# Low parts of the first weights moved from TensorE's products to two vector engines, with fillers on TensorE and four final stores

## The chip, the cores and the metric

One core of a Trainium2 chip runs the kernel in one launch. The metric is device time in microseconds (us). Before the change three runs took 244.52, 245.28 and 245.83 us; the median is 245.28 us. TensorE does the products, VectorE (DVE), ScalarE (ACT) and GpSimd (POOL) the elementwise work, and SyncE (SP) issues nearly all transfers.

## The reference

`x` is (32, 128, 128): 32 batches, 128 positions, 128 features. Cut to what matters:

```python
n1 = layernorm(x)
x  = x + tanh(g_xattn) * einsum('bsd,sod->bso', n1, ctx_1024[itok])   # one 128x128 matrix per position
xt = layernorm(x)
shared = relu(xt @ sW1 + sb1) @ sW2 + sb2
probs  = softmax(xt @ router_W + router_b)            # 15 experts
cw     = the 3 largest of probs, the rest 0
routed = sum_e cw[e] * (relu(xt @ eW1[e] + eb1[e]) @ eW2[e] + eb2[e])
return x + tanh(g_ffn) * (shared + routed)
```

Every expert is computed for every token and weighted by its gate, which is zero for 12 of the 15.

## The kernel before

The 4096 tokens are worked in 8 chunks of 512 (16 positions by 32 batches). In each chunk 16 "units" (the shared network and 15 experts) run through two layers. To keep the precision of f32 on the faster fp32r products, each operand is split in a high part (the value rounded to fp32r) and a low part (the value less its high part), and each layer of a unit is three 128x512 products: high by high, high by low, low by high (`first`, `second`). The second layer runs five units behind the first (`LAG`).

So the 16 weight matrices of the first layer (`w1`) and the 16 of the second (`w2`) need `w1_hi`, `w1_lo`, `w2_hi`, `w2_lo` once, at the start. ScalarE makes the high parts by a copy with a change of type (`hi_w1`, `hi_w2`). The low parts come from three places. Units 0 to 7 of `w1_lo` are made on TensorE by `sum_lo_w1`: a product of the identity with `w1_raw` and one of a negated identity with `w1_hi` into the same bank; ScalarE then copies the bank to `w1_lo` (`copy_lo_w1`). Units 8 to 15 of `w1_lo`, in pairs, and units 0 to 5 of `w2_lo` are subtractions on GpSimd (`lo_w1`, `lo_w2` of that block). The rest of `w2_lo` is subtracted on VectorE (`lo_w2` of that block) at steps 6, 8 and 12 of chunk 0.

The order on each engine is written out by hand; semaphores join the engines. The start goes: transposes of the 32 context matrices on TensorE (L481), their copies, the picking of 16 of them for chunk 0 (`picked_dve`, `picked_act`), the product of chunk 0 with them, here called the crossing (`cross_first`, L514), mean and variance of the result (`stats_first`, VectorE), the power -1/2 (`rsqrt_first`, GpSimd), the normalised values (`norm_first`, VectorE), their transposes (`transpose_first`, TensorE), high and low parts (`hi_first`, `lo_first`), the router's products, softmax and the top three (VectorE), the gates, and the first experts. For chunk 1 SyncE gathers 16 matrices by 16 transfers (L292) before TensorE can do `cross(1)` (L534). `add_cross`, `stats2_of`, `means2` (VectorE), `rsqrt2` (GpSimd), `norm2` (ScalarE) and `transpose_xn2` (L554) then bring chunk 1 to the first layer. `keep_awake(n, bank)` issues n transposes of the identity whose result nobody reads; they are called fillers below. Low parts of the hidden values are made for some units by VectorE and for the rest by GpSimd (both called `low`).

`w1_raw` lies in the place of the last chunks of `x`, so SyncE loads those chunks only after all `w1_lo` parts are made. At the end the last chunk's result is made in two halves (L1328), and each half is stored by two transfers from SyncE and two from ScalarE.

Of the kernel before, what the change touches and what calls it, by code (L numbers as in the profile page):

```python
# [15 lines left out]
def gated_moe_block(nc, x, itok, ctx_w, g_xattn, g_ffn, router_W, router_b, sW1, sb1, sW2, sb2,  # L16
# [89 lines left out]
    with ctx:  # L106
# [6 lines left out]
        def sem(name):  # L113
# [9 lines left out]
        neg_ident = sb("neg_ident", [P, P], F32R)  # L123
# [72 lines left out]
        (ident_made, neg_ident_made, zeros_set, fillers_set, selector_made, idx_step, idx_ready, router_padded, router_split,  # L196
         scales_ready) = (sem(n) for n in
            ("ident_made", "neg_ident_made", "zeros_set", "fillers_set", "selector_made", "idx_step", "idx_ready", "router_padded",
             "router_split", "scales_ready"))
        (ctx_transposed, ctx_copied_act, ctx_copied_dve, picked_act, picked_dve, w1_hi_made, w2_hi_made, w1_lo_summed, w1_lo_act,  # L200
         w1_lo_pool, w2_lo_dve, w2_lo_pool) = (sem(n) for n in
            ("ctx_transposed", "ctx_copied_act", "ctx_copied_dve", "picked_act", "picked_dve", "w1_hi_made", "w2_hi_made",
             "w1_lo_summed", "w1_lo_act", "w1_lo_pool", "w2_lo_dve", "w2_lo_pool"))
# [74 lines left out]
        def _(sp):  # L278
# [66 lines left out]
            sp.wait_ge(w1_lo_act, len(W1_LO_PE))  # L345
# [25 lines left out]
            sp.wait_ge(out_stored[1], 16 * Q * (NCHUNK // 2 + 1))  # L371

        @block.gpsimd
        def _(pool):
# [7 lines left out]
            pool.tensor_scalar(neg_ident[:, :], ident[:, :], -1.0, None, ALU.mult).then_inc(neg_ident_made, 1)  # L382
# [88 lines left out]
        def _(pe):  # L471
# [124 lines left out]
            def first(c, u):  # L596
# [23 lines left out]
            def first_two():  # L620
# [7 lines left out]
                for u in range(2):  # L628
                    pe.wait_ge(w1_lo_act, 1)
# [84 lines left out]
            W1_LO_BANK = [z[3], att_bank]  # L714

            def sum_lo_w1(n):

                a, b = W1_LO_PE[n]
                if n == 0:
                    pe.wait_ge(w1_loaded[0], 32)  # L720
                    pe.wait_ge(neg_ident_made, 1)
                else:
                    pe.wait_ge(first_added, 1)
                nc.tensor.matmul(W1_LO_BANK[n][:, :], ident[:, :], w1_raw[:, a:b, :].rearrange("p e h -> p (e h)"),
                                 start=True, stop=False)
                pe.wait_ge(w1_hi_made, n + 1)
                nc.tensor.matmul(W1_LO_BANK[n][:, :], neg_ident[:, :], w1_hi[:, a:b, :].rearrange("p e h -> p (e h)"),
                                 start=False, stop=True).then_inc(w1_lo_summed, 1)

# [68 lines left out]
        def _(act):  # L798
# [167 lines left out]
            copy_lo_w1(1)  # L966
# [387 lines left out]
```

## Time and profile before

| | us |
|---|---|
| median of three runs | 245.28 |
| lowest, highest | 244.52, 245.83 |
| the profiled execution's own time | 243.44 |
| its span on the core | 241.6 |
| TensorE busy | 230.8 |
| VectorE busy | 179.3 |
| GpSimd busy | 161.5 |
| ScalarE busy | 139.6 |

Start times in a timeline count from the start of the span. Matmuls are pipelined, so a row's duration overlaps with the next row; the distance from start to start is what TensorE spends. "Idle before" names the engine or transfer that ended a wait. The chain of waits goes back from the last instruction to whatever released each step.

### The profile page before, as it was taken

Reading aid. Unit: us, or ns where it says so; the run is one execution under the profiler, and the core shown is the slowest. Engines: PE = TensorE matmul, PEld = TensorE weight load, DVE = VectorE, ACT = ScalarE, POOL = GpSimd, SP = SyncE. Lnnn points to the kernel's source line nnn. Section 1 sums busy time; section 2 is a strip of 40 time slices with the busy share of each in tenths; the row PEclk is TensorE's granted clock in tenths of the full one; section 3 lists DMA queues with packets and bytes.
Section 4 is the critical chain, followed back from the end, with each engine's and each line's share of the span. In section 5 each row is a group of like instructions: output and inputs, shape, how many; then the busy total and the mean of one; then the engine's idle time right before and its main releaser. Section 6 shows DMA issues by size and latency. Waiting matters only on the chain.

```text
span 241.6 us, 4806 instructions
## 1 busy us (share of the span) xinstructions
PE 230.8 (96%) x1343; PEld 187.3 (78%) x1343; DVE 179.3 (74%) x528; ACT 139.6 (58%) x268; POOL 161.5 (67%) x178
## 2 busy tenths in 40 slices
PE   7879999899999999999999999999999999999992
PEld 7737688678778887888788888888788878887881
DVE  3578798986789587976797788857797597845561
ACT  1486957565945883569437762677356645554431
POOL 3223766778985867696758866796469754897840
PEclk9999999999999999999999999999999999999999
DMA  6993398429873499449925952495019701790101
GB/s 185 275 329 111 110 351 266 121 77 361 253 250 90 160 359 338 123 117 393 346 72 194 422 166 65 107 403 196 3 49 341 310 3 50 289 362 0 46 1 43
DMA packets 30684, 46.74 MB, mean 193 GB/s; under 512 B 4393, under 2 KB 23114, under 8 KB 28610
## 3 DMA queue, kind: packets, MB, share of 16 engines
q1 hardware_dynamic: 30080, 46.17, 56.4%
q10 hardware_dynamic: 578, 0.26, 0.4%
q8 instruction: 11, 0.18, 0.3%
q14 instruction: 15, 0.12, 0.2%
HBM read 36.73 MB, written 2.34 MB: 162 GB/s over the span
## 4 chain that ended last, share of the span: by engine, by line
PE 78%; DMA 6%; DVE 5%; ACT 4%; issue 3%; POOL 2%; SPq 1%; DVEq 0%; POOLq 0%; ACTq 0%
PE z L616 11%; PE y_bank L648 11%; PE y_bank L646 11%; PE y_bank L647 11%; PE z L618 10%; PE z L617 10%; DMA gates_all<-in_ctx 3%; DMA gates_all<-gates_scratch 2%; PE att_bank L534 2%; DVE t_all L1198 2%; PE flip_bank L554 1%; PE flip_bank L496 1%; PE small_bank L678 1%; ACT xn L822 1%; PE att_bank L592 1%
## 5 line engine op out<-in xcount | busy, mean ns | idle before, releaser
L443 POOL TENSOR_TENSOR t_lo<-t_all,t_hi 128x512 fp32r<-128x512 f32 x97 | 127.2, 1324 | 45.1 <-ACT t_hi L912 44.8
L912 ACT ACTIVATE t_hi<-t_all 128x512 fp32r<-128x512 f32 x128 | 79.0, 627 | 67.3 <-DVE t_all L1198 65.9
L1198 DVE SCALAR_TENSOR_TENSOR t_all<-z,neg_b1T,gates_all 128x512 f32<-128x512 f32 x120 | 87.8, 743 | 34.3 <-PE z L618 27.2
L616 PE MATMUL z<-x_hi,w_hi 128*128 128x512 f32 x126 | 53.0, 420 | 0.2 <-ACT t_all L902 0.2
L646 PE MATMUL y_bank<-t_hi,w_hi 128*128 128x512 f32 x128 | 50.2, 392 | 0.0
L648 PE MATMUL y_bank<-t_lo,w_hi 128*128 128x512 f32 x128 | 50.1, 391 | 0.0
L647 PE MATMUL y_bank<-t_hi,w_lo 128*128 128x512 f32 x128 | 49.9, 390 | 0.0
L618 PE MATMUL z<-x_hi,w_lo 128*128 128x512 f32 x126 | 49.4, 392 | 0.0
L617 PE MATMUL z<-x_lo,w_hi 128*128 128x512 f32 x126 | 49.2, 390 | 0.0
L1207 DVE TENSOR_TENSOR t_lo<-t_all,t_hi 128x512 fp32r<-128x512 f32 x31 | 26.1, 842 | 5.7 <-ACT t_hi L912 5.7
L646 PEld LDWEIGHTS y_bank<-t_hi,w_hi 128*128 128x128 f32 x128 | 24.0, 188 | 5.4 <-ACT gates_all L887 0.3
L648 PEld LDWEIGHTS y_bank<-t_lo,w_hi 128*128 128x128 f32 x128 | 24.0, 188 | 5.3
L647 PEld LDWEIGHTS y_bank<-t_hi,w_lo 128*128 128x128 f32 x128 | 24.1, 188 | 5.3
L616 PEld LDWEIGHTS z<-x_hi,w_hi 128*128 128x128 f32 x126 | 23.7, 188 | 5.3 <-issue 2.0
L618 PEld LDWEIGHTS z<-x_hi,w_lo 128*128 128x128 f32 x126 | 23.7, 188 | 5.2
L617 PEld LDWEIGHTS z<-x_lo,w_hi 128*128 128x128 f32 x126 | 23.8, 189 | 3.4
L822 ACT ACTIVATE xn<-x_sb,shift,rstd 128x128 f32<-128x128 f32 x28 | 12.2, 483 | 6.0 <-POOL shift L424 5.8
L810 ACT ACTIVATE xn<-x_sb,shift,rstd 128x128 f32<-128x128 f32 x28 | 12.1, 483 | 1.4 <-POOL shift L404 1.4
L397 POOL TENSOR_TENSOR rstd<-var_eps,minus_half 128x4 f32<-128x4 f32 x8 | 8.7, 1083 | 0.7
L1025 DVE BATCH_NORM_STATS2 bn<-x_sb 128x6 f32<-128x128 f32 x32 | 6.9, 278 | 1.9 <-DMA x_sb<-in_x 1.9
L882 ACT ACTIVATE y_sb<-y_bank 128x512 f32<-128x512 f32 x7 | 4.2, 594 | 6.1 <-PE y_bank L648 6.1
L420 POOL TENSOR_TENSOR rstd<-var_eps,minus_half 128x4 f32<-128x4 f32 x7 | 7.3, 1038 | 0.6
(165 smaller groups left out, 260.4 us busy)
## 6 DMA issues: line engine op xcount, KB each, us to landing
gates_all<-gates_scratch SPq DMA_DIRECT2D x16, 1024.0 KB, 7.1
ctx_of_pos<-ctxT SPq DMA_DIRECT2D x112, 64.0 KB, 2.7
gates_all<-gates_scratch SPq DMA_DIRECT2D x14, 512.0 KB, 5.0
gates_all<-gates_scratch SPq DMA_DIRECT2D x8, 768.0 KB, 8.8
x_sb<-in_x SPq DMA_DIRECT2D x30, 64.0 KB, 2.1
out_dram<-out_sb SPq DMA_DIRECT2D x28, 64.0 KB, 1.7
gates_all<-in_ctx SPq DMA_DIRECT2D x3, 512.0 KB, 6.4
gates_all<-in_ctx SPq DMA_DIRECT2D x2, 256.0 KB, 7.9
```

The source lines that it names most:

```text
L443: pool.tensor_tensor(t_lo[n][:, :], t[n], t_hi[n][:, :].bitcast(F32), ALU.subtract).then_inc(t_lo_made_pool, 1)
L616: nc.tensor.matmul(zu, w1_hi[:, u, :], x2_hi[p][:, :], start=True, stop=False)
L617: nc.tensor.matmul(zu, w1_hi[:, u, :], x2_lo[p][:, :], start=False, stop=False)
L618: nc.tensor.matmul(zu, w1_lo[:, u, :], x2_hi[p][:, :], start=False, stop=True).then_inc(z_done, 1)
L646: nc.tensor.matmul(y_bank[:, :], w2_hi[:, u, :], t_hi[n][:, :], start=c == 0 and u == 0, stop=False)
L647: nc.tensor.matmul(y_bank[:, :], w2_lo[:, u, :], t_hi[n][:, :], start=False, stop=False)
L648: mm = nc.tensor.matmul(y_bank[:, :], w2_hi[:, u, :], t_lo[n][:, :], start=False, stop=ends)
L810: last = nc.scalar.activation(xn[:, i, :], x_sb[:, m, :], ACT.Identity, bias=shift1[:, m:m + 1], scale=rstd1[:, m:m + 1])
L822: last = nc.scalar.activation(xn2[:, i, :], x_sb[:, c * TILES + i, :], ACT.Identity, bias=shift2[:, i:i + 1], scale=rstd2[:, i:i + 1])
L912: nc.scalar.activation(t_hi[n][:, :], t[n], ACT.Copy).then_inc(t_hi_made, 1)
L1198: nc.vector.scalar_tensor_tensor(t[n], z[u % Z_BANKS][:, :], neg_b1T[:, u:u + 1], gates_all[:, u - 1, :], ALU.max, ALU.mult).then_inc(t_re ...
L1207: nc.vector.tensor_tensor(t_lo[n][:, :], t[n], t_hi[n][:, :].bitcast(F32), ALU.subtract).then_inc(t_lo_made_dve, 1)
```

## The change

Low parts of `w1`: GpSimd now subtracts units 0 to 11 in six pairs and VectorE subtracts units 12 to 15 in one piece, at step 4 of chunk 0. `sum_lo_w1`, `copy_lo_w1` and the negated identity are gone. Of `w2_lo` GpSimd keeps units 0 to 3 in two pairs, and VectorE does units 4 to 15 in three pieces of four. TensorE gets 12 fillers ahead of the crossing, and 5 and 7 fillers where the products were. On ScalarE the second half of `copy_x1` now stands ahead of `hi_w1(4, 8)`. The last chunk is stored by four transfers of 64 KB when both halves are ready, in place of eight of 32 KB.

```diff
-    W1_LO_PE = [(0, 4), (4, 8)]
-    W1_LO_POOL = [(8, 10), (10, 12), (12, 14), (14, 16)]
-    W2_LO_POOL = [(0, 2), (2, 4), (4, 6)]
-    W2_LO_DVE = [(6, 8), (8, 12), (12, 16)]
+    W1_LO_POOL = [(0, 2), (2, 4), (4, 6), (6, 8), (8, 10), (10, 12)]
+    W1_LO_DVE = [(12, 16)]
+    W2_LO_POOL = [(0, 2), (2, 4)]
+    W2_LO_DVE = [(4, 8), (8, 12), (12, 16)]
...
@@ SyncE
-            sp.wait_ge(w1_lo_act, len(W1_LO_PE))
+            sp.wait_ge(w1_lo_dve, len(W1_LO_DVE))
             sp.wait_ge(w1_lo_pool, len(W1_LO_POOL))
...
-            for half in range(2):
-                sp.wait_ge(out_ready, LAST + half + 1)
-                store_tiles(sp, LAST, 2 * half, 2, range(0, 2))
+            sp.wait_ge(out_ready, LAST + 2)
+            store_tiles(sp, LAST, 0, TILES, range(0, 2))
...
@@ GpSimd
-            pool.tensor_scalar(neg_ident[:, :], ident[:, :], -1.0, None, ALU.mult).then_inc(neg_ident_made, 1)
...
-                pool.wait_ge(w1_hi_made, 3)
+                pool.wait_ge(w1_hi_made, 1 + a // 4 if a < 8 else 3)
...
             pool.wait_ge(first_normed, 2)
-            lo_w1(0)
+            for n in range(0, 3):
+                lo_w1(n)
             rsqrt1(1)
             pool.wait_ge(gates_done, 1)
+            lo_w1(3)
             lo_w2(0)
-            lo_w1(1)
             lo_w2(1)
-            lo_w1(2)
-            lo_w2(2)
-            lo_w1(3)
+            lo_w1(4)
+            lo_w1(5)
...
@@ TensorE
+            keep_awake(12, y_bank)
             cross_first(0)
             cross_first(1)
-            sum_lo_w1(0)
+            keep_awake(5, z[3])
             pe.wait_ge(biases_loaded, 64)
             nc.tensor.transpose(BIAS_BANK[:, 0:NE], b1rows[:, :], ident[0:NE, 0:NE]).then_inc(biases_transposed, 1)
-            keep_awake(2, z[1])
-            sum_lo_w1(1)
+            keep_awake(7, z[3])
             transpose_first(0)
...
@@ ScalarE
             hi_w1(0, 4)
             copy_x1(0)
+            copy_x1(1)
             hi_w1(4, 8)
-            copy_x1(1)
-            copy_lo_w1(0)
             hi_first(0)
             hi_first(1)
             hi_w1(8, 16)
-            copy_lo_w1(1)
...
@@ VectorE
+            def lo_w1(n):
+                a, b = W1_LO_DVE[n]
+                dve.wait_ge(w1_hi_made, 3)
+                nc.vector.tensor_tensor(w1_lo[:, a:b, :], w1_raw[:, a:b, :], w1_hi[:, a:b, :].bitcast(F32),
+                                        ALU.subtract).then_inc(w1_lo_dve, 1)
...
+                    if c == 0 and u == 4:
+                        lo_w1(0)
                     if c == 0 and u == 6:
                         lo_w2(0)
```

TensorE at the crossing, before: L514 is the crossing, L724 and L727 the products of `sum_lo_w1`, L712 the fillers, L542 `transpose_first`.

```order
L481 MATMUL z<-ident,gates_all 128x128 x8
L514 MATMUL att_bank<-ctx_of_pos,xnT 32x128 x8
L514 MATMUL small_bank<-ctx_of_pos,xnT 32x128 x8
L724 MATMUL z<-x_sb,ident 128x512
L727 MATMUL z<-w_hi,neg_ident 128x512
L744 MATMUL z<-ident,b1rows 128x16
L712 MATMUL z<-ident 128x128 x2
L724 MATMUL att_bank<-x_sb,ident 128x512
L727 MATMUL att_bank<-w_hi,neg_ident 128x512
L542 MATMUL flip_bank<-ident,xn 128x128 x2
L712 MATMUL z<-ident 128x128 x5
L542 MATMUL y_bank<-ident,xn 128x128 x2
```

TensorE at the same place now (L709 fillers, L511 the crossing, L539 `transpose_first`):

```order
L478 MATMUL z<-ident,gates_all 128x128 x8
L709 MATMUL y_bank<-ident 128x128 x12
L511 MATMUL att_bank<-ctx_of_pos,xnT 32x128 x8
L511 MATMUL small_bank<-ctx_of_pos,xnT 32x128 x8
L709 MATMUL z<-ident 128x128 x5
L726 MATMUL z<-ident,b1rows 128x16
L709 MATMUL z<-ident 128x128 x7
L539 MATMUL flip_bank<-ident,xn 128x128 x2
L709 MATMUL z<-ident 128x128 x5
L539 MATMUL y_bank<-ident,xn 128x128 x2
L709 MATMUL z<-ident 128x128 x3
```

The four products are gone from between the crossing and `transpose_first`, and 12 fillers stand ahead of the crossing.

GpSimd between the first normalisation and the first low part of hidden values, before (L429 is `lo_w1`, L435 `lo_w2`, L394 to L404 `rsqrt1(1)`, L443 `low`):

```order
L429 TENSOR_TENSOR w_lo<-x_sb,w_hi 128x256
L394 TENSOR_SCALAR var_eps<-mean_var 128x4
L397 TENSOR_TENSOR rstd<-var_eps,minus_half 128x4
L400 TENSOR_SCALAR neg_mean<-mean_var 128x4
L404 TENSOR_TENSOR shift<-neg_mean,rstd 128x4
L435 TENSOR_TENSOR w_lo<-w_raw,w_hi 128x256
L429 TENSOR_TENSOR w_lo<-x_sb,w_hi 128x256
L435 TENSOR_TENSOR w_lo<-w_raw,w_hi 128x256
L429 TENSOR_TENSOR w_lo<-x_sb,w_hi 128x256
L435 TENSOR_TENSOR w_lo<-w_raw,w_hi 128x256
L429 TENSOR_TENSOR w_lo<-x_sb,w_hi 128x256
L443 TENSOR_TENSOR t_lo<-t_all,t_hi 128x512 x2
```

GpSimd there now (L426 is `lo_w1`, L432 `lo_w2`, L391 to L401 `rsqrt1(1)`):

```order
L426 TENSOR_TENSOR w_lo<-x_sb,w_hi 128x256 x3
L391 TENSOR_SCALAR var_eps<-mean_var 128x4
L394 TENSOR_TENSOR rstd<-var_eps,minus_half 128x4
L397 TENSOR_SCALAR neg_mean<-mean_var 128x4
L401 TENSOR_TENSOR shift<-neg_mean,rstd 128x4
L426 TENSOR_TENSOR w_lo<-x_sb,w_hi 128x256
L432 TENSOR_TENSOR w_lo<-w_raw,w_hi 128x256 x2
L426 TENSOR_TENSOR w_lo<-x_sb,w_hi 128x256 x2
L440 TENSOR_TENSOR t_lo<-t_all,t_hi 128x512 x2
```

Three subtractions instead of one stand ahead of `rsqrt1(1)`, and five instead of six between it and the first `low`.

VectorE in steps 4 to 6 of chunk 0, before (L1097 `stats2_of(1)`, L1104 `means2(1)`, L1207 `low`, L1213 `lo_w2`):

```order
L1097 BN_STATS bn<-x_sb 128x6 x2
L1198 SCALAR_TENSOR_TENSOR t_all<-z,neg_b1T,gates_all 128x512
L1207 TENSOR_TENSOR t_lo<-t_all,t_hi 128x512
L1097 BN_STATS bn<-x_sb 128x6 x2
L1104 BN_AGGR mean_var<-bn 128x2 x4
L1198 SCALAR_TENSOR_TENSOR t_all<-z,neg_b1T,gates_all 128x512
L1207 TENSOR_TENSOR t_lo<-t_all,t_hi 128x512
L1025 BN_STATS bn<-x_sb 128x6 x4
L1198 SCALAR_TENSOR_TENSOR t_all<-z,neg_b1T,gates_all 128x512
L1207 TENSOR_TENSOR t_lo<-t_all,t_hi 128x512
L1213 TENSOR_TENSOR w_lo<-w_raw,w_hi 128x256
```

VectorE there now (L1185 is the new `lo_w1`, L1069 `stats2_of(1)`, L1076 `means2(1)`, L1191 `lo_w2`):

```order
L1069 BN_STATS bn<-x_sb 128x6 x2
L1170 SCALAR_TENSOR_TENSOR t_all<-z,neg_b1T,gates_all 128x512
L1179 TENSOR_TENSOR t_lo<-t_all,t_hi 128x512
L1185 TENSOR_TENSOR w_lo<-x_sb,w_hi 128x512
L1069 BN_STATS bn<-x_sb 128x6 x2
L1076 BN_AGGR mean_var<-bn 128x2 x4
L1170 SCALAR_TENSOR_TENSOR t_all<-z,neg_b1T,gates_all 128x512
L1179 TENSOR_TENSOR t_lo<-t_all,t_hi 128x512
L997 BN_STATS bn<-x_sb 128x6 x4
L1170 SCALAR_TENSOR_TENSOR t_all<-z,neg_b1T,gates_all 128x512
L1179 TENSOR_TENSOR t_lo<-t_all,t_hi 128x512
L1191 TENSOR_TENSOR w_lo<-w_raw,w_hi 128x512
```

One 128x512 subtraction has come in ahead of the second half of `stats2_of(1)`, and the first `lo_w2` has doubled in size.

## Rows read from the trace of the kernel before

**Rows 1.** The page: busy time, granted clock in 40 slices.

```profile
PE 230.8 (96%) x1343; PEld 187.3 (78%) x1343; DVE 179.3 (74%) x528; ACT 139.6 (58%) x268; POOL 161.5 (67%) x178
...
PEclk9999999999999999999999999999999999999999
```

**Rows 2.** Waits of TensorE: engine, line, tile, releaser: total us, times, longest.

```profile
PE flip_bank L554 <- ACT xn L822: 1.0, 2, 0.6
...
PE flip_bank L592 <- DVE gates_tok L1171: 0.6, 1, 0.6
...
PE small_bank L534 <- DMA ctx_of_pos<-ctxT: 0.3, 1, 0.3
```

**Rows 3.** Timeline of TensorE, 8 to 30 us: start, us, engine, line, operation.

```profile
14.29 0.97 PE L514 MATMUL att_bank<-ctx_of_pos,xnT 128*32 128x128 f32 x16 [1.51 <-DVE ctx_of_pos L1250]
...
15.98 1.12 PE L724 MATMUL z<-x_sb,ident 128*128 128x512 f32 x2
...
18.79 0.38 PE L542 MATMUL flip_bank<-ident,xn 128*128 128x128 f32 x2
19.01 0.71 PE L712 MATMUL z<-ident 128*128 128x128 f32 x5
19.55 0.38 PE L542 MATMUL y_bank<-ident,xn 128*128 128x128 f32 x2
...
28.31 1.08 PE L534 MATMUL small_bank<-ctx_of_pos,xnT 128*32 128x128 f32 x32 [0.33 <-DMA ctx_of_pos<-ctxT]
```

**Rows 4.** TensorE's weight loads of the fillers: ns min/median/max.

```profile
L712 PEld LDWEIGHTS y_bank<-ident x29: 138/226/229, 1.5 to 26.7; 128*128 128x128 f32 x29
...
L712 PEld LDWEIGHTS z<-ident x10: 138/141/142, 17.4 to 19.9; 128*128 128x128 f32 x10
```

**Rows 5.** Timeline of VectorE, 14 to 46 us.

```profile
17.53 0.34 DVE L1068 TENSOR_SCALAR xn<-x_sb,mean_var,rstd 128x128 f32<-128x128 f32 x1
18.21 0.60 DVE L1068 TENSOR_SCALAR xn<-x_sb,mean_var,rstd 128x128 f32<-128x128 f32 x2 [0.33 <-POOL rstd L410]
...
18.93 0.18 DVE L1263 TENSOR_TENSOR router_parts<-router_w,router_parts 128x16 fp32r<-128x16 f32 x1
...
20.39 0.42 DVE L1075 TENSOR_TENSOR x_lo<-y_bank,x_hi 128x256 fp32r<-128x256 f32 x1 [0.34 <-ACT x_hi L844]
...
28.89 1.18 DVE L1207 TENSOR_TENSOR t_lo<-t_all,t_hi 128x512 fp32r<-128x512 f32 x1
...
33.01 0.67 DVE L1207 TENSOR_TENSOR t_lo<-t_all,t_hi 128x512 fp32r<-128x512 f32 x1
...
37.68 0.42 DVE L1213 TENSOR_TENSOR w_lo<-w_raw,w_hi 128x256 fp32r<-128x256 f32 x1
```

**Rows 6.** Timeline of GpSimd, 0 to 60 us.

```profile
17.42 0.75 POOL L410 TENSOR_TENSOR rstd<-var_eps,minus_half 128x2 f32<-128x2 f32 x1 [0.18 <-DVE var_eps L1060]
21.44 0.74 POOL L429 TENSOR_TENSOR w_lo<-x_sb,w_hi 128x256 fp32r<-128x256 f32 x1 [3.27 <-ACT w_hi L922]
22.25 0.23 POOL L394 TENSOR_SCALAR var_eps<-mean_var 128x4 f32<-128x4 f32 x1
...
46.57 1.29 POOL L443 TENSOR_TENSOR t_lo<-t_all,t_hi 128x512 fp32r<-128x512 f32 x1 [0.99 <-ACT t_hi L912]
```

**Rows 7.** Timeline of GpSimd, 24 to 32 us.

```profile
25.32 0.73 POOL L435 TENSOR_TENSOR w_lo<-w_raw,w_hi 128x256 fp32r<-128x256 f32 x1 [1.04 <-DVE gates_tok L1171]
...
28.77 0.74 POOL L429 TENSOR_TENSOR w_lo<-x_sb,w_hi 128x256 fp32r<-128x256 f32 x1
```

**Rows 8.** The chain of waits, 29 to 52 us: start, us, what.

```profile
46.68 1.28 DVE gates_tok L1164
```

**Rows 9.** Timeline of SyncE, 0 to 62 us.

```profile
15.80 11.11 SPq L292 DMA_DIRECT2D ctx_of_pos<-ctxT  x16
```

**Rows 10.** Timeline of the end, all engines.

```profile
238.01 0.47 DVE L1328 SCALAR_TENSOR_TENSOR out_sb<-flip_bank,scales,x_sb 128x256 f32<-128x256 f32 x1
238.13 1.80 ACTq L275 DMA_DIRECT2D out_dram<-out_sb  x4
```

More of the change, by code:

```diff
@@ L194, in gated_moe_block @@
         out_stored = [sem(f"out_stored{p}") for p in range(2)]
-        (ident_made, neg_ident_made, zeros_set, fillers_set, selector_made, idx_step, idx_ready, router_padded, router_split,
+        (ident_made, zeros_set, fillers_set, selector_made, idx_step, idx_ready, router_padded, router_split,
          scales_ready) = (sem(n) for n in
-            ("ident_made", "neg_ident_made", "zeros_set", "fillers_set", "selector_made", "idx_step", "idx_ready", "router_padded",
+            ("ident_made", "zeros_set", "fillers_set", "selector_made", "idx_step", "idx_ready", "router_padded",
              "router_split", "scales_ready"))
-        (ctx_transposed, ctx_copied_act, ctx_copied_dve, picked_act, picked_dve, w1_hi_made, w2_hi_made, w1_lo_summed, w1_lo_act,
-         w1_lo_pool, w2_lo_dve, w2_lo_pool) = (sem(n) for n in
+        (ctx_transposed, ctx_copied_act, ctx_copied_dve, picked_act, picked_dve, w1_hi_made, w2_hi_made, w1_lo_dve, w1_lo_pool,
+         w2_lo_dve, w2_lo_pool) = (sem(n) for n in
             ("ctx_transposed", "ctx_copied_act", "ctx_copied_dve", "picked_act", "picked_dve", "w1_hi_made", "w2_hi_made",
-             "w1_lo_summed", "w1_lo_act", "w1_lo_pool", "w2_lo_dve", "w2_lo_pool"))
+             "w1_lo_dve", "w1_lo_pool", "w2_lo_dve", "w2_lo_pool"))
         (biases_transposed, biases_copied, off_summed, off_hi, off_parts, off_transposed, off_ready) = (
@@ L433, in lo_w2 @@
                 a, b = W2_LO_POOL[n]
-                pool.wait_ge(w2_hi_made, 1 + a // 4)
+                pool.wait_ge(w2_hi_made, 1)
                 pool.tensor_tensor(w2_lo[:, a:b, :], w2_raw[:, a:b, :], w2_hi[:, a:b, :].bitcast(F32),
@@ L606, in first @@
                         pe.wait_ge(w1_lo_pool, piece(W1_LO_POOL, u) + 1)
-                    if u == 4:
-                        pe.wait_ge(w1_lo_act, 2)
+                    if u in (a for a, b in W1_LO_DVE):
+                        pe.wait_ge(w1_lo_dve, piece(W1_LO_DVE, u) + 1)
                 if u == Z_BANKS:
@@ L628, in first_two @@
                 for u in range(2):
-                    pe.wait_ge(w1_lo_act, 1)
+                    pe.wait_ge(w1_lo_pool, 1)
                     nc.tensor.matmul(z[u][:, :], w1_hi[:, u, :], x2_lo[0][:, :], start=False, stop=False)
@@ L712, in keep_awake @@
                     nc.tensor.transpose(bank[:, 0:P], ident[:, :], ident[:, :])
[L714 to L728, printed above, removed]
             pe.wait_ge(ident_made, 2)
@@ L739, in _ @@
                 transpose_ctx(m)
+            keep_awake(12, y_bank)
             cross_first(0)
             cross_first(1)
-            sum_lo_w1(0)
+            keep_awake(5, z[3])
             pe.wait_ge(biases_loaded, 64)
             nc.tensor.transpose(BIAS_BANK[:, 0:NE], b1rows[:, :], ident[0:NE, 0:NE]).then_inc(biases_transposed, 1)
-            keep_awake(2, z[1])
-            sum_lo_w1(1)
+            keep_awake(7, z[3])
             transpose_first(0)
-            keep_awake(5, z[1])
+            keep_awake(5, z[3])
             transpose_first(1)
-            keep_awake(3, z[1])
+            keep_awake(3, z[3])
             first_two()
@@ L1014, in _ @@
                 nc.scalar.activation(y_sb[:, own], y_bank[:, own], ACT.Copy).then_inc(y_copied, 1)
-            for half in range(2):
-                act.wait_ge(out_ready, LAST + half + 1)
-                store_tiles(act, LAST, 2 * half, 2, range(2, Q))
+            act.wait_ge(out_ready, LAST + 2)
+            store_tiles(act, LAST, 0, TILES, range(2, Q))
         @block.vector
```

10 lines of the change are left out of this document (2 added, 8 removed).

## The prediction

> **What bounds the kernel now.** I read the page first. TensorE is busy for 230.8 of 241.6 us and its granted clock stands at the full level in all 40 slices [rows 1], so nothing is to be had in the long middle: a gain must come out of TensorE's waits. The waits of TensorE come next: 1.5 us ahead of the crossing [rows 3], then only a few short ones once the experts run [rows 2], 0.3 us for the transfer of chunk 1's matrices, 0.6 us for the normalised values of chunk 1 and 0.6 us for its gates. Those two 0.6 us are on the chain of waits, which between 29 and 39 us runs over VectorE, GpSimd and ScalarE and not over TensorE. Last I read the timelines of the start [rows 3, 5, 6, 9] and of the end [rows 10]. The picture is: a serial start until the first experts, a first chunk in which VectorE's chain sets two waits of TensorE, seven chunks of dense products, and a serial end.
>
> **The start.** `sum_lo_w1` goes from TensorE. From 15.98 us to the first normalised transposes at 18.79 us [rows 3] TensorE works without a gap, while the first half of the normalised values is ready at 17.53 + 0.34 = 17.87 us and the second at 18.21 + 0.60 = 18.81 us [rows 5]. TensorE is late for both. Now there stand 12 fillers and one bias transpose; a filler costs (19.55 - 19.01) / 5 = 0.11 us from start to start [rows 3], so 1.3 us and some 0.2 us more, from about 16.0 to 17.6 us. The first transposes go at about 17.9, five fillers later TensorE waits for 18.81, and the second ones go at about 18.9 in place of 19.55 us. That is 0.65 us of gain on this stretch. What is late next is VectorE's and GpSimd's arithmetic, since 18.81 us is set by the power on GpSimd that starts at 17.42 [rows 6], which nothing here moves.
>
> ScalarE loses two copies and gets `copy_x1(1)` ahead of one `hi_w1`; it had waits there, and I cost both at nothing. The 12 fillers ahead of the crossing take 12 x 0.11 = 1.3 us of the 1.5 us wait [rows 3] and end before the matrices are picked. Cost nothing; without that cover they would cost up to 1.3 us, and the bound on the other side is a clock that would have fallen, below.
>
> **What GpSimd's three subtractions do to it.** They start when both halves are normalised, about 18.87 us, and run to about 21.0 us (0.74 us the first [rows 6], then (28.77 - 25.32) / 5 = 0.69 each [rows 7]). `rsqrt1(1)` behind them takes its first input at 22.25 us before [rows 6], which is 21.6 even with all 0.65 us gained, so the queue behind them is not late. But `L1263`, a subtraction of VectorE with both inputs in SBUF, starts at 18.93 us [rows 5]. A row shows what then happens: the `low` at 28.89 us takes 1.18 us where the one at 33.01 takes 0.67 [rows 5], and GpSimd's subtraction began at 28.77 and ended at 29.51 [rows 7]; 29.51 + 0.56 is where the long one ends. And the gates' product of 128x60 took 1.28 us at 46.68 [rows 8] beside a GpSimd subtraction from 46.57 to 47.86 [rows 6]. So the later starter waits for the end of the other. `L1263` would wait from 18.93 to 19.60, and `lo_first` and the router behind it: the first router product then goes at about 20.15 us, no earlier than before, and `lo_first(1)` at 20.05 in place of 20.39 [rows 5]. Of 0.65 us there remain 0.34 on VectorE's chain. The bounds are 0.65 (`L1263` gets in first) and 0 (one more piece of 0.69 in the way); I take 0.34, from the row it is nearest to.
>
> The Trainium skill, SBUF — State Buffer, section Who interferes with whom, states it as a rule that speaks against this change: a VectorE instruction with two SBUF inputs and a GpSimd instruction that reads SBUF exclude each other, and the second to issue blocks fully. By that rule the sum is the one above; if the two shared the port without blocking, the start would keep 0.65 us. The trace agrees (1.18 against 0.67 us).
>
> **The first experts.** VectorE's chain shifts by 0.34 us up to the gates. GpSimd then has five pieces in place of six, 5 x 0.69 = 3.5 us from about 24.98, done at 28.47; VectorE's `low` comes at 28.89 - 0.34 = 28.55 and is no longer held. That gives another 0.5 us (1.18 - 0.67): 0.84 in all. TensorE, however, cannot use any of it yet. `cross(1)` starts when the last of 16 transfers has landed, 28.31 us [rows 3], and SyncE issues them from 15.80 for 11.11 us, about 0.7 each [rows 9], behind loads that this change does not touch. The 0.3 us wait there grows to about 0.6 to 1.1 us. `add_cross` on VectorE would come at 29.8 us, after the crossing's end at 29.4, so VectorE does keep its 0.84 us.
>
> **The new work on VectorE.** `lo_w1` of 128x512 goes in ahead of `stats2_of(1)`'s second half and `means2(1)`. Its price is the `low` of the same shape, 0.67 us [rows 5]. 0.84 - 0.67 = 0.17 us is what is left at `means2(1)`, from which GpSimd, ScalarE and TensorE's 0.6 us wait [rows 2] hang. Two steps on, `lo_w2` grows from 0.42 us [rows 5] to 0.67: another 0.25 us, beside TensorE's work, ahead of the first mean of chunk 2, and it can eat the 0.17 us at the next hold of GpSimd. Bounds for all before the middle: -0.6 (TensorE's whole wait goes, VectorE unblocked at L1263) and +0.3 us (no gain kept and the 0.25 us on the chain). I take -0.2.
>
> SyncE now waits for VectorE's piece (about 33 us) before loading two later chunks of `x`. Behind that wait stand only those loads and the gates of chunk 1; but it arrives there only after the second gather, some 11 us after 26.9 us at the earliest (16 more transfers at 0.7 us), so the wait is over before it begins. Cost nothing. The low parts are needed by unit 12's product, long after 33 us, and by unit 4's second layer, which TensorE has three steps after VectorE makes them; nothing waits, and if it did it would be by less than that 0.25 us.
>
> **The end.** The last addition ends at 238.01 + 0.47 = 238.48 us. ScalarE spends 1.80 us on four issues from 238.13 [rows 10], 0.45 each, to 239.93; the span ends 1.7 us later at 241.6. Now two issues start at about 238.55, are out at 239.45, and the last lands 1.7 us later: 241.15, less 0.45. The piece is twice as large; I take -0.4, bounds -0.5 and 0 (landing later by the saved time).
>
> **Sum.** -0.2 - 0.4 = -0.6 us on the profiled execution's 243.44 us (span 241.6 and 1.84 around it): 242.8. The median of the runs shown is 245.28, which is 1.84 above that execution; I carry the difference over and get **244.7 us**. Its own range is 244.1 to 245.3. What a measurement can tell from no change here is about 0.5%, 1.2 us.
>
> **Rivals.**
>
> *The clock.* The first fillers load weights at 226 ns, those after 17 us at 141 [rows 4]: early on TensorE runs at the lower of its levels (1.2 GHz), though the granted clock reads full, and the later ones at the upper (2.4 GHz). If in most executions the clock falls back in the 1.5 us wait ahead of the crossing, the stretch from 14.29 to 18.79 us [rows 3] runs slower there, and the 12 fillers would prevent it. For it: the timed runs are 1.1 to 2.4 us above the profiled one. Against it: in the profiled one it did not fall, and the transfers at 28.31 us hide part. Price: the crossing's 1.7 us (15.98 - 14.29) doubled, less the 0.3 us of TensorE's wait for the transfer, about -1.4 us more: 243.3.
>
> *The start is hidden and the end lands no earlier.* The transfers hold TensorE, the extra 0.67 + 0.25 us undo VectorE's gain, and the 64 KB pieces take the saved issue time. Against it: the arithmetic of the issues. No change: 245.3.
>
> *GpSimd's hold moves.* VectorE's added 0.67 + 0.25 = 0.92 us is not paid for by the start (`L1263` and `lo_first` both held), and the gates' product of chunk 1, which now begins 0.11 us after a GpSimd `low` [rows 6, 8], falls behind a fresh one more: 1.29 us. TensorE waits for these gates already, so it all counts: 0.92 + 1.29 - 0.4 = +1.8, 247.1 us. It decides as soon as VectorE's gain ahead of `means2(1)` is below 0.67 us and the two reach that place in another order. Against it: both hang on the same ScalarE step, so their order should stay.
>
> **How the numbers follow.** Forecast 0.52, clock 0.20, nothing at all 0.18, hold moved 0.10. Faster by over 0.5% is below 244.05: the clock rival and a tenth or so of the first case, 0.28. Slower by over 0.5% is above 246.5: 0.08. Within: 0.64. The range 243.0 to 245.8 leaves out the third of the clock case that would be larger and the hold.
>
> **What would show it.** In the profile after: `transpose_first` at 17.9 and 18.9; `L1263`'s successor near 0.8 us long beside GpSimd's first piece; `cross(1)` still at 28.3 with a longer wait for the transfer; the first `low` of VectorE at 0.67 us; TensorE's wait for chunk 1's normalised values between 0.1 and 0.6; the last issues 0.9 us long. Wrong it would be if `cross(1)` started well before 28 us, if the wait for chunk 1's gates grew by over a microsecond, or if the span shrank by more than 1 us.

## The result and the profile after

The changed kernel takes 243.75 us (median of 20 runs, 242.81 to 245.93) against 244.72 us for the kernel before (20 runs, 243.42 to 246.72). The ratio is 0.9954 with a 95% interval of 0.9936 to 0.9973: 1.0 us, or 0.5%, faster. The forecast was a gain of 0.6 us, and 244.7 us counted from a median of three runs, 245.28, that twenty runs have brought down to 244.72. The span of the profiled execution shrank by 0.6 us too, from 241.6 to 241.0. That is not the forecast's 0.6, as the experiments show: its parts are others, and one part of the gain is invisible in a profile in which the clock did not fall.

The page: span, busy time and the granted clock in 40 slices:

```profile
span 241.0 us, 4833 instructions
...
PE 230.9 (96%) x1359; PEld 188.6 (78%) x1359; DVE 181.4 (75%) x529; ACT 138.8 (58%) x266; POOL 161.9 (67%) x178
...
PEclk9999999999999999999999999999999999999999
```

TensorE does as much work as before [rows 1] in a span that is 0.6 us shorter.

The timeline of TensorE, 8 to 30 us (start, length, engine, line, operation, idle time before and its releaser; L709 are the fillers, L511 the crossing, L539 `transpose_first`, L570 the router, L531 `cross(1)`):

```profile
12.55 1.47 PE L709 MATMUL y_bank<-ident 128*128 128x128 f32 x12
14.22 0.97 PE L511 MATMUL att_bank<-ctx_of_pos,xnT 128*32 128x128 f32 x16 [0.20 <-DVE ctx_of_pos L1228]
...
16.75 0.98 PE L709 MATMUL z<-ident 128*128 128x128 f32 x7
17.85 0.44 PE L539 MATMUL flip_bank<-ident,xn 128*128 128x128 f32 x2
18.12 0.71 PE L709 MATMUL z<-ident 128*128 128x128 f32 x5
18.78 0.44 PE L539 MATMUL y_bank<-ident,xn 128*128 128x128 f32 x2
...
19.95 0.28 PE L570 MATMUL small_bank<-router_parts,x_hi 128*128 128x32 f32 x1 [0.40 <-DVE x_lo L1047]
...
27.90 1.08 PE L531 MATMUL small_bank<-ctx_of_pos,xnT 128*32 128x128 f32 x32 [0.38 <-DMA ctx_of_pos<-ctxT]
```

The 12 fillers end inside the wait that was 1.5 us [rows 3] and is now 0.20. `transpose_first` runs at 17.85 and 18.78 instead of 18.79 and 19.55. The router comes only at 19.95, behind a wait of 0.40 for the low part of x.

The timeline of VectorE (L1241 is the short subtraction that was L1263, L1047 `lo_first`, L1179 `low`, L1185 the new `lo_w1`, L1191 `lo_w2`, L1109 the shifted logits: logits less their largest, ahead of the softmax), and the same for GpSimd (L426 `lo_w1`, L394 the power -1/2, L440 `low`):

```profile
18.12 0.60 DVE L1040 TENSOR_SCALAR xn<-x_sb,mean_var,rstd 128x128 f32<-128x128 f32 x2 [0.33 <-POOL rstd L407]
...
18.85 0.72 DVE L1241 TENSOR_TENSOR router_parts<-router_w,router_parts 128x16 fp32r<-128x16 f32 x1
...
19.82 0.41 DVE L1047 TENSOR_TENSOR x_lo<-y_bank,x_hi 128x256 fp32r<-128x256 f32 x1
...
28.40 0.68 DVE L1179 TENSOR_TENSOR t_lo<-t_all,t_hi 128x512 fp32r<-128x512 f32 x1
...
32.62 0.68 DVE L1185 TENSOR_TENSOR w_lo<-x_sb,w_hi 128x512 fp32r<-128x512 f32 x1
...
33.73 0.38 DVE L1076 BATCH_NORM_AGGREGATE mean_var<-bn 128x2 f32<-128x6 f32 x4
...
37.30 0.69 DVE L1191 TENSOR_TENSOR w_lo<-w_raw,w_hi 128x512 fp32r<-128x512 f32 x1
...
39.48 0.68 DVE L1191 TENSOR_TENSOR w_lo<-w_raw,w_hi 128x512 fp32r<-128x512 f32 x1
...
43.09 1.21 DVE L1109 TENSOR_TENSOR shifted<-logits,top 128x60 f32<-128x60 f32 x1
```

```profile
18.81 2.12 POOL L426 TENSOR_TENSOR w_lo<-x_sb,w_hi 128x256 fp32r<-128x256 f32 x3 [0.72 <-DVE xn L1040]
...
29.23 2.56 POOL L440 TENSOR_TENSOR t_lo<-t_all,t_hi 128x512 fp32r<-128x512 f32 x2 [0.88 <-ACT t_hi L893]
...
39.51 1.55 POOL L394 TENSOR_TENSOR rstd<-var_eps,minus_half 128x4 f32<-128x4 f32 x1
...
41.68 3.79 POOL L440 TENSOR_TENSOR t_lo<-t_all,t_hi 128x512 fp32r<-128x512 f32 x3
```

L1241 takes 0.72 us where it took 0.18 [rows 5], because GpSimd's three subtractions began 0.04 us earlier; the first `low` takes 0.68 in place of 1.18 us, because GpSimd is done before it. `lo_w1` takes 0.68 and delays `means2(1)` by about that. The last row of VectorE, L1109, is longer than it was. The rows of before that go with these (VectorE L1213, L1137; GpSimd L397, L443):

```profile
39.60 0.68 DVE L1213 TENSOR_TENSOR w_lo<-w_raw,w_hi 128x512 fp32r<-128x512 f32 x1
...
43.47 0.96 DVE L1137 TENSOR_TENSOR shifted<-logits,top 128x60 f32<-128x60 f32 x1
```

```profile
39.79 1.39 POOL L397 TENSOR_TENSOR rstd<-var_eps,minus_half 128x4 f32<-128x4 f32 x1
...
41.80 3.78 POOL L443 TENSOR_TENSOR t_lo<-t_all,t_hi 128x512 fp32r<-128x512 f32 x3
```

TensorE's waits, and SyncE's gather (L291):

```profile
PE flip_bank L551 <- ACT xn L803: 0.8, 1, 0.8
PE flip_bank L589 <- DVE gates_tok L1143: 0.6, 1, 0.6
...
PE small_bank L531 <- DMA ctx_of_pos<-ctxT: 0.4, 1, 0.4
```

```profile
15.54 10.96 SPq L291 DMA_DIRECT2D ctx_of_pos<-ctxT  x16
```

The waits ahead of chunk 1's normalised values (0.8, was 0.6) and its gates (0.6 in both) are still there [rows 2]. TensorE comes to the first earlier and waits longer.

The end, all engines (L1308 the last addition, L274 the stores):

```profile
237.55 0.47 DVE L1308 SCALAR_TENSOR_TENSOR out_sb<-flip_bank,scales,x_sb 128x256 f32<-128x256 f32 x1
...
238.06 0.85 ACTq L274 DMA_DIRECT2D out_dram<-out_sb  x2
```

Two issues of 0.85 us in all replace four of 1.80 [rows 10], but they begin 0.4 us later (0.51 us behind the start of the last addition, before 0.12), and from the end of the last issue to the end of the span there are now 241.0 - 238.91 = 2.1 us, where there were 1.7.

### The profile page after: what moved, and what is told of

It is laid out like the page before. It is cut to its first block, busy times and chain, and to the rows that moved or that the text cites. A ratio compares the mean times of both kernels' runs of the same rounds, so it can differ in the third digit from the quotient of the medians.

```text
span 241.0 us, 4833 instructions
## 1 busy us (share of the span) xinstructions
PE 230.9 (96%) x1359; PEld 188.6 (78%) x1359; DVE 181.4 (75%) x529; ACT 138.8 (58%) x266; POOL 161.9 (67%) x178
## 4 chain that ended last, share of the span: by engine, by line
PE 81%; DVE 8%; DMA 3%; ACT 2%; issue 2%; POOL 1%; SPq 1%; DVEq 0%; POOLq 0%; ACTq 0%
PE z L613 12%; PE y_bank L643 11%; PE y_bank L645 11%; PE y_bank L644 11%; PE z L615 11%; PE z L614 11%; DMA gates_all<-in_ctx 3%; PE att_bank L531 3%; DVE t_all L1170 2%; PE flip_bank L551 1%; PE att_bank L589 1%; PE small_bank L675 1%; PE flip_bank L493 1%; PE small_bank L572 1%; PE small_bank L570 1%
## 5 line engine op out<-in xcount | busy, mean ns | idle before, releaser
L440 POOL TENSOR_TENSOR t_lo<-t_all,t_hi 128x512 fp32r<-128x512 f32 x97 | 127.7, 1331 | 45.0 <-ACT t_hi L893 44.8
L1179 DVE TENSOR_TENSOR t_lo<-t_all,t_hi 128x512 fp32r<-128x512 f32 x31 | 26.2, 846 | 6.0 <-ACT t_hi L893 6.0
L394 POOL TENSOR_TENSOR rstd<-var_eps,minus_half 128x4 f32<-128x4 f32 x8 | 8.8, 1104 | 0.7
L709 PE MATMUL y_bank<-ident 128*128 128x128 f32 x41 | 7.4, 351 | 1.5 <-POOL ident L375 1.5
L709 PEld LDWEIGHTS y_bank<-ident 128*128 128x128 f32 x41 | 6.8, 189 | 1.7 <-POOL ident L375 1.5
```

The costliest lines, as they stand in the source:

```text
L440: pool.tensor_tensor(t_lo[n][:, :], t[n], t_hi[n][:, :].bitcast(F32), ALU.subtract).then_inc(t_lo_made_pool, 1)
L709: nc.tensor.transpose(bank[:, 0:P], ident[:, :], ident[:, :])
L1179: nc.vector.tensor_tensor(t_lo[n][:, :], t[n], t_hi[n][:, :].bitcast(F32), ALU.subtract).then_inc(t_lo_made_dve, 1)
```

## The experiments

Ten further kernels and the changed one once more ran beside the kernel before, 10 to 12 runs each. The time of this kernel scatters by some 3 us from run to run, so the median of 12 runs is good to about 0.3%, too coarse for terms of 0.2 us. Two other measures are finer. One is the place of TensorE's landmarks in each profile, counted from the start of the crossing. The other is the mean granted clock that each run lists: it is either at 0.995 or above, or at 0.993 or below, with nothing between. It does not say where in the run the clock fell. Values from 0.995 to 0.998 need not cost anything: in the profile of `b1_fillers` below, at 0.996, the clock is full up to 241 us and falls only in the last two, behind the last products.

**The eight stores put back.** `a1_eight_stores` is the changed kernel with

```diff
-            sp.wait_ge(out_ready, LAST + 2)
-            store_tiles(sp, LAST, 0, TILES, range(0, 2))
+            for half in range(2):
+                sp.wait_ge(out_ready, LAST + half + 1)
+                store_tiles(sp, LAST, 2 * half, 2, range(0, 2))
```

and the same on ScalarE. Expected:

> The changed kernel with the eight final stores of 32 KB of before. If the stores are worth the issue time they save, as I predicted, the last two issues end near 1.8 us after the first half is ready and this is 0.4 us slower than the changed kernel, 0.6 us faster than before. If the larger pieces give the time back in landing, as the profile after suggests (2.1 us from the last issue's end to the end of the span, 1.7 before), it is 0.1 to 0.2 us slower than the changed kernel.

Measured 244.06 us, ratio 0.9972 (0.9946 to 0.9997). Its span is 241.8 us, and its end reads (same view as above; L1310 the last addition):

```profile
238.19 0.47 DVE L1310 SCALAR_TENSOR_TENSOR out_sb<-flip_bank,scales,x_sb 128x256 f32<-128x256 f32 x1
...
238.31 1.79 ACTq L274 DMA_DIRECT2D out_dram<-out_sb  x4
```

From the start of the last addition to the end of the span: 241.8 - 238.19 = 3.61 us here, 3.59 in the kernel before, 3.45 in the changed kernel. `d1_four_stores` is the opposite edit, the kernel before with only the four stores:

> The kernel before with only the four final stores of 64 KB. If the saved issues count in full, 0.4 us faster than before; if the larger pieces land later and give most back, 0.1 to 0.2 us, which these runs cannot tell from nothing. Its mean clock should fall to 0.993 or below in about a quarter of the runs, as in the kernel before, since the 12 fillers are not there.

It took 244.31 us, ratio 0.9986 (0.9955 to 1.0018), and that stretch is 241.8 - 238.37 = 3.43 us. Over all profiles it is 3.59 to 3.63 with eight stores (four of them) and 3.39 to 3.51 with four (nine, mean 3.45). So the four stores are worth 0.16 us, and the second expectation of the two holds: the larger pieces give back more than half.

**The fillers taken out, and put in alone.** `a2_no_fillers` is the changed kernel without `keep_awake(12, y_bank)` ahead of `cross_first(0)`; `b1_fillers` is the kernel before with only that line.

> The changed kernel without the 12 fillers ahead of the crossing. If they hide in a wait and the clock does not care, the same as the changed kernel within 0.3 us. If the clock theory holds (in a good part of the executions TensorE falls to its lower level in that wait), it is 0.4 us or more slower than the changed kernel and its runs scatter more widely.

> The kernel before with only the 12 fillers ahead of the crossing. Wait theory: the same as before within 0.3 us. Clock theory: 0.4 us or more faster than before.

Measured 244.72 us, ratio 0.9997 (0.9966 to 1.0027), without them; 244.13 us, ratio 0.9973 (0.9949 to 0.9997), with nothing but them. So the clock theory, which I had given 0.20, cannot be put away: the fillers alone gain about 0.6 us by the medians, at least 0.1 by the interval. `b2_low_parts` moves only the low parts (no 12 fillers, eight stores):

> Only the move of the low parts (with the fillers in the places of the products): no fillers ahead of the crossing and the eight stores of before. If the first chunk's chain on VectorE is what gains, most of the change's 1 us is here: 0.3 to 0.8 us faster than before. If fillers or stores carry the gain, it is the same as before within 0.2 us.

It took 244.18 us, ratio 0.9974 (0.9943 to 1.0004), and its profile happened to catch a fall of the clock. Busy times and, in the column before the last two, the granted clock in stretches after the crossing:

```profile
14.00:15.00 1.00, 0.73 (x16) 0.34 (x16) 1.00 (x7) 1.00 (x5) 0.00 (x0) 1.00 1.14 345
...
15.50:16.00 0.50, 0.50 (x12) 0.29 (x10) 0.47 (x4) 0.28 (x2) 0.00 (x0) 0.77 1.13 342
16.00:17.00 1.00, 1.00 (x5) 0.78 (x5) 0.93 (x7) 0.50 (x2) 0.60 (x1) 0.50 1.15 347
...
18.00:19.00 1.00, 1.00 (x7) 1.00 (x6) 0.90 (x4) 0.00 (x0) 0.28 (x2) 0.50 0.89 259
...
19.50:20.00 0.50, 0.50 (x7) 0.50 (x5) 0.15 (x2) 0.33 (x1) 0.50 (x1) 1.00 0.11 26
```

and the timeline of TensorE there (L512 the crossing, L710 fillers, L540 `transpose_first`):

```profile
14.15 0.97 PE L512 MATMUL att_bank<-ctx_of_pos,xnT 128*32 128x128 f32 x16 [1.51 <-DVE ctx_of_pos L1229]
...
15.85 1.33 PE L710 MATMUL z<-ident 128*128 128x128 f32 x5
...
17.33 1.75 PE L710 MATMUL z<-ident 128*128 128x128 f32 x7
18.87 0.53 PE L540 MATMUL flip_bank<-ident,xn 128*128 128x128 f32 x2
```

At 14 us the clock is at the upper level, 2.4 GHz. TensorE has done nothing for 1.51 us; then it does the crossing, still at the upper level (15.85 - 14.15 = 1.70 us from start to start, in the kernel before 1.69). Only behind it is the clock at 0.50, which is 1.2 GHz, from about 15.8 to 19.2 us: seven fillers take 1.54 us from start to start of the next group, 0.22 each, where in the same place of the changed kernel they take (17.85 - 16.75) / 7 = 0.16 and elsewhere 0.11 [rows 3]. `transpose_first` starts 4.72 us behind the start of the crossing in place of 3.63. The profiles of the kernel before and of the changed one do not show it, since the clock did not fall in those executions.

The runs' mean clocks say how often it does:

| kernels | runs | at 0.993 or below |
|---|---|---|
| before | 97 | 28 |
| others without fillers ahead of the crossing (a2, b2, d1) | 36 | 8 |
| with 4 or 12 of them (changed kernel twice, a1, b1, c1, d3) | 80 | 0 |
| with 12, but VectorE's `lo_w1` later (c2, c3, below) | 24 | 10 |
| with 12, but the gather ahead of a load (c4, below) | 10 | 10 |

The 28 runs of the kernel before average 245.80 us, its other 69 average 244.36. So a fall costs 1.44 us there, give or take 0.27, and comes in 29% of the runs: 0.42 us in the mean. This is the part of the gain that no comparison of two profiles with a full clock can show. It need not be the fillers' alone. With the low parts moved (`a2`, `b2`) the 6 runs with a fall average 245.19 and the other 18 244.36, which is 0.83 us, give or take 0.43: a fall seems to cost less once the four long products are gone from the stretch that it slows.

**How many fillers.** `d3_four_fillers` has 4 in place of 12; `d2_after_again` is the changed kernel beside it.

> The changed kernel with 4 fillers in place of 12 ahead of the crossing, so that a wait of about 1.1 us is left there (0.2 with 12, 1.5 with none). If what matters is how much of that wait is filled, some runs fall to 0.993 or below, fewer than the quarter without fillers, and the mean is up to 0.4 us above the changed kernel's; if any filler is enough, none does.

> The changed kernel once more, on the chip of the other two. Clock theory: no run at a mean clock of 0.993 or below, 0.4 to 0.5 us of its 1.0 us over before from that and the rest from the first chunk's chain and the end.

With four: 244.07 us, ratio 0.9975 (0.9948 to 1.0002), no run of 12 with a fallen clock. The changed kernel: 243.59 us, ratio 0.9954 (0.9926 to 0.9983), none either. Against a rate of a quarter, none in 12 has a chance of 3%, so four seem to be enough for the clock; whether the other eight are worth anything the times don't tell.

**GpSimd's hold of VectorE.** `c1_router_first` is the changed kernel with one more line ahead of GpSimd's three subtractions:

```diff
             pool.wait_ge(first_normed, 2)
+            pool.wait_ge(router_split, 2)
             for n in range(0, 3):
```

> The changed kernel, in which GpSimd starts its three subtractions only after VectorE has split the router's weights, so the short subtraction with two inputs in SBUF is ahead of them. Port theory: it takes 0.18 us in place of 0.72, TensorE's 0.4 us wait for the low part of x goes, VectorE's chain is 0.3 us earlier up to the first means of chunk 1, and the wait of TensorE for chunk 1's normalised values shrinks by up to 0.3; in time 0 to 0.3 us. Rival (the length of that row has another cause, such as a late input): the row stays near 0.7 us.

Measured 244.02 us, ratio 0.9967 (0.9935 to 0.9999). The timeline of VectorE (L1242 the subtraction) and that of TensorE (L552 `transpose_xn2`, L590 the gates of chunk 1):

```profile
19.01 0.18 DVE L1242 TENSOR_TENSOR router_parts<-router_w,router_parts 128x16 fp32r<-128x16 f32 x1
```

```profile
38.53 0.63 PE L552 MATMUL flip_bank<-ident,xn 128*128 128x128 f32 x4 [0.43 <-ACT xn L804]
...
48.64 0.65 PE L590 MATMUL flip_bank<-ident,gates_tok 128*112 128x128 f32 x4 [0.59 <-DVE gates_tok L1144]
```

The subtraction takes 0.18 us again, in place of 0.72, and nothing but the order of the two engines was changed. The rule of the Trainium skill, SBUF — State Buffer, Who interferes with whom, that the second of the two to issue blocks until the first is done, is borne out by these two numbers. TensorE reaches L552 another 0.2 us earlier, but the gates where it was: from the start of the crossing (14.37) they are 34.27 us away, in the changed kernel 34.24.

**The new subtraction put later.** `c2_later` has VectorE's `lo_w1` at step 7 in place of step 4, `c3_both` that and the line of `c1`.

> The changed kernel with VectorE's subtraction of units 12 to 15 at step 7 in place of step 4, behind the means of chunk 1. If those means carry TensorE's wait of 0.8 us at the normalised values of chunk 1, that wait falls to about 0.2 and TensorE is 0.5 us earlier at 39 us; in time 0.2 to 0.5 us, unless the gates of chunk 1 (held by GpSimd's subtractions) take it back, in which case the wait ahead of them grows by as much and the time stays.

> Both of the last two. If the chain on VectorE bounds chunk 0, the two add up: TensorE waits for nothing at 39 us and is up to 0.8 us earlier there. If the gates of chunk 1 bound, TensorE comes to them as late as in the changed kernel, and the time is the changed kernel's.

Measured 243.88 us, ratio 0.9960 (0.9935 to 0.9986), and 243.70 us, ratio 0.9940 (0.9908 to 0.9971). Neither differs from the changed kernel beyond the scatter. The landmarks of TensorE, in us from the start of the crossing, and in the last column the start of GpSimd's run of three `low` (the row at 41.68 us of the changed kernel):

| kernel | normalised values of chunk 1 | gates of chunk 1 | GpSimd's three `low` |
|---|---|---|---|
| before | 24.67 | 34.29 | 27.51 |
| b1, fillers alone | 24.67 | 34.39 | 27.62 |
| d1, stores alone | 24.67 | 34.28 | 27.51 |
| changed kernel | 24.37 | 34.24 | 27.46 |
| changed kernel again | 24.38 | 34.47 | 27.69 |
| a2, no fillers | 24.38 | 34.26 | 27.49 |
| d3, four fillers | 24.37 | 34.25 | 27.48 |
| a1, eight stores | 24.39 | 34.37 | 27.59 |
| c1, router first | 24.16 | 34.27 | 27.49 |
| c2, subtraction later | 24.32 | 34.21 | 27.46 |
| c3, both | 24.12 | 34.03 | 27.26 |
| b2, low parts, clock fallen | 25.16 | 35.06 | 28.28 |

The move of the low parts gains 0.30 us or more at the first landmark in every profile whose clock held, and nothing beyond 0.1 us at the second, but for the 0.26 us of `c3`. The last column shows why. The gates of chunk 1 come 6.75 to 6.78 us behind the start of GpSimd's run in all twelve profiles, as the shifted logits end just after the second `low` of that run. What VectorE gains ahead of them counts only if GpSimd's run starts earlier too, as in `c3`:

```profile
41.39 3.78 POOL L440 TENSOR_TENSOR t_lo<-t_all,t_hi 128x512 fp32r<-128x512 f32 x3
```

What holds the run is the row of GpSimd ahead of it, the power (L394), which takes 1.55 us in the changed kernel and 1.39 before; in `c2` and `c3`, where no subtraction of VectorE is running as it starts, it takes 1.04. It lies beside VectorE's second `lo_w2`, and in the ten profiles other than `c2` and `c3` the run starts 2.20 or 2.21 us behind the start of that subtraction. VectorE comes to its first `lo_w2` 0.31 us ahead of before, counted from the crossing (37.30 us, before 37.68). That one now takes 0.69 in place of 0.42 us, and so the second starts only 0.05 us ahead (39.48, before 39.60), and with it the run and the gates. In the second profile of the changed kernel they come 0.18 us later than before, so 0.05 is nothing that one could rely on.

I had expected `c2` to gain 0.5 us at the first landmark and it gained 0.05: its profile had a wait of 0.5 us there still, so the means alone did not carry it. Both `c2` and `c3` also had a mean clock of 0.990 to 0.993 in 10 of 24 runs, though the fillers ahead of the crossing are in them; these ten average 244.10 us and the other 14 243.66. Their profiles caught executions in which it had not fallen, so where it falls in them stays open.

**The gather earlier.** `c4_gather_first` issues the last load of the second layer's weights behind the gather of chunk 1, not ahead of it.

> The changed kernel with the gather of chunk 1's matrices issued ahead of the last load of the second layer's weights. If the landing of the gather alone holds the second crossing, that starts 0.7 us earlier (27.2 in place of 27.9 us) and TensorE's wait there goes; the time stays, because TensorE then waits as much longer for VectorE's chain at 39 us. Rival, the transfers' place in the queue does not matter (they wait for the copies of the context): the crossing stays at 27.9.

Measured 247.61 us, ratio 1.0110 (1.0078 to 1.0142): slower than the kernel before by 2.7 us by that ratio, and than the changed kernel by nearly 4, which neither theory had. SyncE (L291 the gathers, L336 the load, L308 the gates of chunk 0), and the busy times and granted clock by stretch:

```profile
14.89 11.76 SPq L291 DMA_DIRECT2D ctx_of_pos<-ctxT  x16
26.69 0.59 SPq L336 DMA_DIRECT2D w_raw<-in_L_ffn_eW  x1
...
31.35 1.30 SPq L308 DMA_DIRECT2D gates_all<-gates_scratch  x3
```

```profile
32.00:36.00 4.00, 4.00 (x27) 3.53 (x27) 2.65 (x10) 1.19 (x3) 1.26 (x3) 1.00 0.92 351
36.00:40.00 4.00, 2.08 (x14) 1.77 (x12) 4.00 (x12) 2.76 (x6) 1.65 (x4) 1.00 1.02 333
40.00:44.00 4.00, 3.70 (x17) 3.32 (x17) 3.38 (x9) 2.08 (x5) 3.60 (x6) 0.68 0.85 258
44.00:48.00 4.00, 4.00 (x15) 3.52 (x15) 2.05 (x15) 1.64 (x5) 3.36 (x3) 0.50 0.44 120
```

The first issue of the gather went 0.65 us earlier, but its sixteen took 11.76 us in place of 10.96, and `cross(1)` started at 28.18 us and not at 27.2: 0.12 us earlier than in the changed kernel, counted from the crossing. TensorE waited 0.24 us ahead of it for a copy of VectorE and no longer for the transfer, so the landing had held it, but with little to spare. The spread of chunk 0's gates was issued at 31.35, 2.3 us later than in the changed kernel (29.07). It needs the write of the gates to have landed, and the 512 KB load now stands right ahead of that write: the write was issued at 27.32 and had landed about 4.0 us later, where a write of this size takes 1.6 us in the median of this run. TensorE then waited 2.2 us for the values that hang on these gates:

```profile
40.30 0.63 PE L551 MATMUL flip_bank<-ident,xn 128*128 128x128 f32 x4 [2.22 <-ACT xn L803]
```

It was busy for 2.08 of the 4 us before 40, and then its clock fell: 0.68 and 0.50 in the next two stretches. All ten of its runs have a mean clock of 0.993 or below. As behind the crossing, the fall follows a wait, here one that I had not meant to make.

**What is left.** Compare only runs in which the clock held: 32 of the changed kernel average 243.74 us, 69 of the kernel before 244.36, a difference of 0.62 us, give or take 0.30. Of this I can place 0.16 at the end and 0.05 at the gates of chunk 1. The rest, about 0.4, may be partly scatter: with a held clock, `a2` and `d3`, which also have the moved low parts and the four stores, average 244.60 and 244.08 us, where the kernel before beside them averages 244.37 and 244.10. In the two first profiles the rest lies behind 50 us, where waits come and go between executions of one and the same kernel. The second profile of the changed kernel has a span of 242.5 us, 1.5 more than the first, and its timeline of TensorE shows where:

```profile
68.81 1.08 PE L531 MATMUL att_bank<-ctx_of_pos,xnT 128*32 128x128 f32 x32 [0.77 <-issue]
...
92.82 1.08 PE L531 MATMUL att_bank<-ctx_of_pos,xnT 128*32 128x128 f32 x32 [0.55 <-ACT xnT L813]
```

These 1.3 us of waits at `cross` are 0.24 in the first profile, and in the profile of the kernel before there is none. Whether the change makes them rarer, by 0.4 us or by nothing, these runs don't tell.

## Why the prediction was right, point by point

*The size came out by parts that were each off.* I forecast -0.2 in the start and -0.4 at the end, and nothing from the fillers. Measured are about 0.42 us in the mean from falls of the clock that no longer come, 0.16 at the end, some 0.05 from the start at the gates, and about 0.4 that I could not place. That the time lay in the range is partly luck: the two terms of my sum delivered 0.2 of their 0.6 us, and a mechanism that I had left out of the sum made up for them.

*The start.* `transpose_first` at 17.9 and 18.9 was forecast and came at 17.85 and 18.78. That L1263 would be held to about 0.8 us was forecast and came at 0.72; the test with the line on GpSimd shows the cause. The release of the first `low` (0.68 us) came as told. `lo_first(1)` came 0.50 us earlier against the crossing (19.82, before 20.39) where I had 0.34. So VectorE's chain kept 0.3 us net of `lo_w1` where I had 0.17.

*`cross(1)` pinned at 28.31.* It started at 27.90, not 28.3, and its wait was 0.38, not 0.6 to 1.1: the gather itself was issued 0.26 us earlier and took 0.15 us less, which the change doesn't touch. That the landing held it is borne out by `c4`, where the wait for the transfer is gone, but a copy of VectorE let `cross(1)` start only 0.12 us earlier; the place of a transfer is only good to some tenths.

*The 0.25 us of the larger `lo_w2` and GpSimd's next hold.* I had said they can eat the gain, and took -0.2 for the whole start all the same. They ate it: the landmark table has 0.30 at the values and 0.05 at the gates. The larger first `lo_w2` took it on VectorE; the second then held GpSimd's power as late as before, GpSimd's run of three `low` started only 0.05 us earlier, and the shifted logits, 0.31 us earlier themselves, grew from 0.96 to 1.21 us waiting for the same end. The -0.2 for the start is a term that was too large: it measured 0.05. The arithmetic of a chain ahead of such a hold gives an arrival, not a gain.

*The end, -0.4.* This step failed in size: it measured 0.16. The issue time saved was about as computed, 0.85 against 1.80 us with a start 0.4 us later. I took 1.7 us from the last issue to the end of the span for the larger pieces too, where it was 2.1. My bounds (-0.5 and 0) held it.

*The fillers, cost and gain nothing.* Their cost was nothing, as told. Their gain I put in a rival: that the clock falls in the wait ahead of the crossing "in most executions", at 1.4 us. The price agrees with the 1.44 us, but by luck: I had priced the crossing itself at half pace, and in the profile of `b2` it ran at full pace (1.70 us); the stretch behind it was slowed. The share was 29% and not most. A mechanism that takes part in some of the executions should have stood in the sum with its share, and the scatter of the runs (1.1 to 2.4 us above the profiled one) was the hint. The Trainium skill, TensorE: Matmul & The Clock Gate, Part 1, says that the point at which the clock changes varies between runs of one kernel. The runs here agree in so far as the same kernel shows the fall in 28 of 97 runs and not in the others.

*GpSimd's hold moves, +1.8.* It did not happen: the gates' product of chunk 1 takes 1.27 us after as 1.28 before [rows 8].

## What to carry to other kernels

A profile is one execution; this kernel scatters by over 1%, and a third or more of the gain lay in something that a profile with a full clock does not contain. List the mean granted clock of every run beside its time before deciding what a filler is worth. A gain on a chain counts only behind the last engine that holds it: here the gates followed the start of GpSimd's run of 1.3 us subtractions, and 0.3 us gained on VectorE came to 0.05, because one larger subtraction of VectorE had kept that run where it was. And when a transfer is issued earlier, look at what is now right behind it in the queue: issuing one gather 0.65 us earlier cost nearly 4 us.

## What the runs showed of the hardware

In about a quarter of the executions of kernels with a wait of 1.5 us ahead of the crossing the mean clock shows a fall (36 of 133), and in none of 80 runs of five kernels with four or twelve transposes in that wait. One profile shows the place: 1.2 GHz from the end of the crossing on. Other changes of the order brought falls back in spite of the fillers (`c2` and `c3`, 10 of 24 runs; `c4`, all ten), in `c4` behind a wait of 2.2 us.

The granted clock read full in all 40 slices of the profile of before, and yet the first fillers ran at half the later pace:

```profile
1.51 5.33 PE L712 MATMUL y_bank<-ident 128*128 128x128 f32 x24 [1.51 <-POOL ident L377]
```

The next row starts at 6.67 us, so a filler took 0.21 us against 0.11 later [rows 3], and its weight load 226 against 141 ns [rows 4]; the pace is the better witness at the very start.

From the end of the last issue to the end of the span passed 2.1 us with stores of 64 KB and 1.7 us with stores of 32 KB, which made four stores hardly better than eight. A subtraction of 16 elements per partition on VectorE took 0.72 us when GpSimd's subtraction had begun 0.04 us earlier, and 0.18 us when it had not.
